# Softmax maxima kept in PSUM and turned to rows by VectorE, in an fp32 attention kernel

### Which function is being tuned?

```python
x = x + att(_gn(x), ...)          # _gn: 32 groups, over the whole input

# att(m):
m_norm = (m - mu) * lax.rsqrt(var + EPS) * ln_w + ln_b
q = _to_heads(m_norm @ wq.T, B, s, i, h, d)
k = _to_heads(m_norm @ wk.T, B, s, i, h, d)
v = _to_heads(m_norm @ wv.T, B, s, i, h, d)
gate = sigmoid(_to_heads(m_norm @ wg.T + bg, B, s, i, h, d))
...                               # q, k, v and gate times the mask
logits = einsum('bihqd,bihkd->bihqk', q, k) / sqrt(d)
logits = where(pair_mask, logits, -1e9)
attn = softmax(logits, axis=-1)
o = einsum('bihqk,bihkd->bihqd', attn, v)
o = o * gate * mv
o = o.transpose(...).reshape(B, i, s, h * d) @ wo.T + bo
```

### Which lines change?

The maxima are written to PSUM bank 5, beside the sums. VectorE splits them there, with the queries on the partitions, into a tile padded to 32 columns, and turns this to rows by its transpose of 32x32 squares, four instructions for each column. `run_shift` and its two TensorE transposes are gone. `run_sums` waits for the split rather than for the finished rows. The two DMAs of the rows now both wait for the last transpose. Besides, the odd column's reciprocal, its store and its load come sooner on VectorE, ScalarE and SyncE, and SyncE loads the mask of pair + 2 once the last `run_st` of the pair is done, rather than once q is drained.

```diff
+        max_parts = sb("max_parts", [P, NQ, SQUARE], F32R)      # SQUARE = 32
+        shift = sb("shift", [SQUARE, S], F32R)
-        m_psum = psum[0:NH, 5, P:P + S]
+        neg_max = psum[:, 5, P:P + NQ * NH].rearrange("p (q h) -> p q h", q=NQ)
...
             def body(pair, half, par, first, left):             # SyncE
+                if not first:
+                    load_rsum(2 * pair - 1, 1)
                 if not (isinstance(pair, int) and pair < 2):
                     store_out(pair - 2, par)
                 if left >= 1:
-                    stack_k(pair + 1, 1 - par, (0,))
-                if not first:
-                    load_rsum(2 * pair - 1, 1)
-                if left >= 1:
-                    stack_k(pair + 1, 1 - par, (1, 2, 3))
+                    stack_k(pair + 1, 1 - par, range(4))
...
-                    sp.wait_ge(s_drained["q"], 2 * pair + 6)
+                    sp.wait_ge(s_st, 8 * pair + 8)
                     load_mask(pair + 2, par)
                     stack_q(pair + 2, par)
...
             def send_shift(c, col, par):                        # ScalarE
-                for r, made in enumerate((s_hi["m"], s_shift)):
-                    act.wait_ge(made, c + 1)
+                act.wait_ge(s_shift, c + 1)
+                for r in range(2):
...
                 if not first:
                     og_hi(c - 2, 0)
+                    store_rsum(c - 1, 1)
                 exps(c, 1)
-                if not first:
-                    store_rsum(c - 1, 1)
...
             def split_shift(c):                                 # VectorE
-                dve.wait_ge(s_filled["m"], c + 1)
+                for h in range(2):
+                    dve.wait_ge(s_max[h], 4 * c + 4)
+                nc.vector.tensor_copy(max_parts[:, :, 0:NH], neg_max).then_inc(s_max_hi, 1)
+                dve.wait_ge(s_max_hi, c + 1)
+                nc.vector.tensor_tensor(max_parts[:, :, NH:2 * NH], neg_max, max_parts[:, :, 0:NH].bitcast(F32), ALU.subtract)\
+                         .then_inc(s_max_lo, 1)
                 if not (isinstance(c, int) and c == 0):
                     dve.wait_ge(s_shift_row, 32 * c)
-                nc.vector.tensor_copy(shift[:, 0, :], m_psum).then_inc(s_hi["m"], 1)
-                dve.wait_ge(s_hi["m"], c + 1)
-                nc.vector.tensor_tensor(shift[:, 1, :], m_psum, shift[:, 0, :].bitcast(F32), ALU.subtract)\
-                         .then_inc(s_shift, 1)
+                dve.wait_ge(s_max_lo, c + 1)
+                rows = shift[:, :].rearrange("h (q b t) -> h b q t", q=NQ, t=SQUARE)
+                for b in range(P // SQUARE):
+                    last = nc.vector.transpose(rows[:, b, :, :].bitcast(F32),
+                                               max_parts[SQUARE * b:SQUARE * (b + 1), :, :].bitcast(F32))
+                last.then_inc(s_shift, 1)
...
                 c = 2 * pair
+                if not first:
+                    reciprocal(c - 1)
                 maxes(c + 1, 0)
...
-                if not first:
-                    reciprocal(c - 1)
                 maxes(c + 1, 2)
...
-            def run_shift(c):                                   # TensorE, and its calls
-                pe.wait_ge(s_max[0], 4 * c + 4)
-                pe.wait_ge(s_max[1], 4 * c + 4)
-                if not (isinstance(c, int) and c < 2):
-                    pe.wait_ge(s_rsum, c - 1)
-                for q in range(NQ):
-                    last = nc.tensor.transpose(m_psum[:, q * P:(q + 1) * P], neg_max[:, q, :], ident[:, :])
-                last.then_inc(s_filled["m"], 1)
...
             def run_sums(c, more):
+                if more:
+                    pe.wait_ge(s_max_lo, c + 2)
                 if not (isinstance(c, int) and c == 0):
                     pe.wait_ge(s_rsum, c)
-                if more:
-                    pe.wait_ge(s_shift, c + 2)
```

More of the change, by code:

```diff
@@ L18 @@
 STAT_TOKENS = 32
+SQUARE = 32
 STAT_BUFFERS = 3
@@ L29 @@
         ("g", 0): 1, ("g", 1): 0, ("out", 0): 1, ("out", 1): 0}
-KINDS = ("zt", "q", "k", "v", "g", "out", "m")
+KINDS = ("zt", "q", "k", "v", "g", "out")
 PASSES = ((0, 0), (0, 1), (1, 0))
@@ L138, in build_msa @@
         gt = [sb(f"gt{b}", [P, NM, 2 * S]) for b in range(2)]
-        neg_max = sb("neg_max", [P, NQ, NH])
-        shift = sb("shift", [NH, 2, S], F32R)
+        max_parts = sb("max_parts", [P, NQ, SQUARE], F32R)
+        shift = sb("shift", [SQUARE, S], F32R)
         rsum = sb("rsum", [P, P])
@@ L202, in build_msa @@
         s_filled = {k: sem(f"s_{k}_filled") for k in KINDS}
-        s_hi = {k: sem(f"s_{k}_hi") for k in ("zt", "q", "k", "m")}
+        s_hi = {k: sem(f"s_{k}_hi") for k in ("zt", "q", "k")}
         s_drained = {k: sem(f"s_{k}_drained") for k in KINDS}
@@ L208, in build_msa @@
         s_max = [sem(f"s_max{h}") for h in range(2)]
+        s_max_hi = sem("s_max_hi")
+        s_max_lo = sem("s_max_lo")
         s_shift = sem("s_shift")
@@ L543, in send_shift @@
             def send_shift(c, col, par):
-                for r, made in enumerate((s_hi["m"], s_shift)):
-                    act.wait_ge(made, c + 1)
+                act.wait_ge(s_shift, c + 1)
+                for r in range(2):
                     dst = qs[par][SHIFT_ROW + r:SHIFT_ROW + r + 1, :, col * S:(col + 1) * S].bitcast(F32)
-                    act.dma_start(dst, shift[:, r, :].bitcast(F32)).then_inc(s_shift_row, 16)
+                    act.dma_start(dst, shift[NH * r:NH * (r + 1), :].bitcast(F32)).then_inc(s_shift_row, 16)
             def store_rsum(c, b):
@@ L805, in gate @@
                          .then_inc(s_og_raw, 1)
+            link(nc.vector.memset(max_parts[:, :, :].bitcast(F32), 0.0))
             dve.wait_ge(s_gn_scale_kept, 1)
@@ L1098, in _ @@
             run_sm(0, 0, 0, 0, 3)
-            run_shift(0)
             run_job("k", 0, 0, 1, 0)
@@ L1109, in body @@
                         run_job(kind, number, pair, 1, par)
-                run_shift(c + 1)
                 if not first:
```

### What did one profiled run look like?

One profiled execution on the slowest core, in us unless ns is written; L12 is line 12 of the kernel. 1 busy time (PEld: TensorE's weight loads), 2 busy tenths in 40 slices (PEclk: granted clock), 3 DMA queues, 4 the chain that ended last, 5 costly groups with the idle time before them and its releaser, 6 DMA issues.

```text
span 4039.0 us, 106083 instructions
## 1 busy us (share of the span) xinstructions
PE 3781.5 (94%) x37116; PEld 3231.9 (80%) x37116; DVE 3129.1 (77%) x6294; ACT 1850.6 (46%) x2332; POOL 3229.0 (80%) x2352
## 2 busy tenths in 40 slices
PE   1189999999999999999999999999999999999997
PEld 1178888888888888888888888888888888888886
DVE  8967777777777777777777777777777777777774
ACT  0034445444444444445444444444445444444443
POOL 1058888888888888888888888888888888888885
PEclk9999999999999999999999999999999999999998
DMA  9666666666666666676676666667666666666664
GB/s 414 284 158 185 175 191 182 182 192 172 190 178 187 189 175 190 175 191 182 179 193 173 189 179 186 190 172 191 176 191 183 178 190 175 191 178 186 190 164 121
DMA packets 439547, 764.18 MB, mean 189 GB/s; under 512 B 69964, under 2 KB 108748, under 8 KB 437452
## 3 DMA queue, kind: packets, MB, share of 16 engines
q1 hardware_dynamic: 393976, 741.93, 64.9%
q10 hardware_dynamic: 45536, 21.79, 2.1%
HBM read 272.44 MB, written 84.16 MB: 88 GB/s over the span
## 4 chain that ended last, share of the span: by engine, by line
PE 36%; SPq 31%; DMA 12%; DVE 7%; POOL 7%; issue 7%; DVEq 0%; ACT 0%; POOLq 0%; ACTq 0%
SPq L285 21%; PE psum L991 15%; DMA rsum_all<-rsum_rows 10%; SPq L293 6%; PE psum L1040 6%; PE psum L1012 6%; PE psum L1053 5%; POOL og_lo L472 3%; POOL og L468 3%; DVE gn_stats L692 3%; SPq L298 2%; DVE stage_q L774 2%; SPq L278 1%; PE psum L1068 1%; DMA xs<-in_x_dram 1%
## 5 line engine op out<-in xcount | busy, mean ns | idle before, releaser
L754 DVE TENSOR_REDUCE neg_max<-psum 128x2 f32<-128x512 f32 x2048 | 1308.9, 681 | 244.0 <-PE psum L1040 243.9
L480 POOL TENSOR_TENSOR key_sums<-probs 128x1024 f32<-128x1024 f32 x512 | 1226.2, 2395 | 293.7 <-ACT probs L540 292.0
L540 ACT ACTIVATE probs<-psum 128x1024 f32<-128x1024 f32 x1024 | 1050.1, 1025 | 609.7 <-PE psum L1053 608.7
L1040 PE MATMUL psum<-ks,qs 97*128 97x256 f32 x4096 | 665.4, 285 | 10.2 <-DMA ks<-stage_k 7.3
L1053 PE MATMUL psum<-qs,ks 99*128 99x256 f32 x4096 | 668.6, 286 | 5.5 <-ACT probs L540 3.7
L1040 PEld LDWEIGHTS psum<-ks,qs 97*128 97x128 f32 x4096 | 597.5, 191 | 63.2 <-issue 9.4
L1053 PEld LDWEIGHTS psum<-qs,ks 99*128 99x128 f32 x4096 | 563.3, 192 | 7.7 <-ACT probs L540 4.8
L1068 PE MATMUL psum<-probs,v 128*32 128x256 f32 x8192 | 498.5, 384 | 1.8 <-issue 1.8
L468 POOL TENSOR_TENSOR og<-og_raw,rsum_all 128x512 f32<-128x512 f32 x256 | 327.5, 1279 | 154.6 <-DMA rsum_all<-rsum_rows 148.3
L796 DVE RECIPROCAL rsum<-psum 128x128 f32<-128x128 f32 x256 | 243.7, 952 | 248.9 <-PE psum L1083 248.9
L472 POOL TENSOR_TENSOR og_lo<-og,og_hi 128x512 fp32r<-128x512 f32 x256 | 330.2, 1290 | 120.3 <-ACT og_hi L556 120.1
(11 more groups left out here) (138 smaller groups left out, 7923.1 us busy)
## 6 DMA issues: line engine op xcount, KB each, us to landing
qs<-stage_q SPq DMA_DIRECT2D x1536, 128.0 KB, 2.4
ks<-stage_k SPq DMA_DIRECT2D x1530, 128.0 KB, 2.7
xs<-in_x_dram SPq DMA_DIRECT2D x16, 4096.0 KB, 20.6
xt<-in_x_dram SPq DMA_DIRECT2D x128, 512.0 KB, 4.0
xb<-in_x_dram SPq DMA_DIRECT2D x128, 512.0 KB, 3.5
rsum_all<-rsum_rows SPq DMA_DIRECT2D x256, 256.0 KB, 3.1
out_dram<-xb SPq DMA_DIRECT2D x128, 512.0 KB, 2.9
rsum_rows<-rsum ACTq DMA_DIRECT2D x256, 64.0 KB, 2.4
```

Of the source, the lines that this page charges most:

```text
L480: nc.gpsimd.tensor_tensor(key_sums[:, m, :, :], probs[:, m, 0, :, :], probs[:, m, 1, :, :], ALU.add)\
L540: nc.scalar.activation(probs[:, unit // 2, unit % 2, :, :].rearrange("p g q -> p (g q)"), st_psum.rearrange("p b n -> p (b n)"), ACT.Exp). ...
L754: nc.vector.tensor_reduce(neg_max[:, :, unit + 4 * h], sm_psum[:, h, :].rearrange("p (q k) -> p q k", q=NQ), X, ALU.max, negate=True).then ...
L1040: last = nc.tensor.matmul(sm_psum[:, h, q * S:(q + 1) * S], qs[par][0:ROWS_MAX, head, col * S + q * P:col * S + (q + 1) * P], ks[par][0:RO ...
```

### How long did it take before?

| | before |
|---|---|
| median of three runs | 4037.26 us |
| profiled execution: its own time, its span | 4040.76 us, 4039.0 us |
| PE busy (matmuls) | 3781.5 us, 94% |
| DVE busy | 3129.1 us, 77% |
| POOL busy | 3229.0 us, 80% |
| ACT busy | 1850.6 us, 46% |
| granted TensorE clock, mean | 0.995 |
| DMA | 764.18 MB, 189 GB/s |

### What did the forecast say?

The prediction took TensorE's job order to bound the pairs. 4037 us minus 67 (transposes) minus 25 (og_lo wait) plus 13 (new wait for key sums) gave 3958 us, 8 times in 10 between 3925 and 3995 us.

### What happened to the run time?

New time over old: 0.9844, so faster.

The kernel after takes 3976.26 us (median of five runs, 3971.03 to 3978.38), against 4038.19 us before (five runs): ratio 0.9844, 95% interval 0.9831 to 0.9858, 62 us less. The profiled execution spans 3969.2 us. The time lies in the predicted range, 18 us above the predicted one.

The account below looks back on a forecast made before the run.

Parts of the forecast that it names:

- TensorE bounds the pairs: TensorE's fixed, almost gapless job order sets the 29.35 us period; what leaves it comes off, unless another chain takes over.
- The two transposes on TensorE: Two transposes per column leave TensorE's order: 0.26 us saved per column, 67 us over 256 columns.
- The wait of the odd output projection for GpSimd's og_lo: Odd column's output projection on TensorE: og_lo ready about 1 us sooner, saving 0.2 us per pair, 25 us.
- A give-back of 0.1 us per pair: Odd column's second half of sums on TensorE: a new wait for the key sums, costing 13 us in all.
- VectorE ... adds nothing. SyncE's order gets looser: VectorE's short operations replace two splits at no cost, as it idles 23%; SyncE's looser order got no size.
- The rival named: Transposes and reciprocal before the first maxima delay VectorE, 0.8 us more per pair, 4060 us; chance of slower 0.04.

### Why the time was nearly right and its reasons were not

The main cause of the outcome is the mask load on SyncE. Before, SyncE issued it after q was drained and ahead of the twelve loads of the q stack, in a fixed order, so that its 0.76 us of issuing and its wait delayed all twelve. That put the mask load into a ring, a chain of waits that comes back to its own start one pair later, and this ring set the time of a pair: drain of q, mask load, 12 issues of the q stack, store, 3 of the k stack, the row sums' load, GpSimd's two operations, the odd output projection, and TensorE's jobs back to the drain. Changing its wait alone, with every other part as before, took the kernel from 4040 to 3984 us, ratio 0.9861, and the stretch from the drain of q to the q stack's first load from 1.79 to 0.76 us. Putting the wait for the drain of q back in the whole change took the kernel to 4086 us, ratio 1.0118. As a table, ratios to the kernel before:

| | mask load late | mask load soon |
|---|---|---|
| neither part | 1 | 0.9861 |
| maxima turned by VectorE | 1.0096 | 0.9787 |
| row sums' moves | 1.0073 | not run |
| both | 1.0118 | 0.9844 |

Point by point:

- "TensorE bounds the pairs" was the step that failed. It was read from a TensorE almost without gaps (busy 2463 of 2500 us from 1000 to 3500 us, 98.5%), and from its single named wait of 0.4 us per pair. But that one wait closed a ring, and a ring needs no larger gap to bound: whatever is taken off TensorE outside it returns as wait at the same place. With the transposes off TensorE and the mask load late, the distance from the logits to the odd output projection grew from 1.06 to 1.47 us, and the kernel was 41 us slower, of which some 13 us are a second wait that this run had on SyncE. The chain of waits on the page before had it: TensorE 36%, SyncE's issues 31%, DMA 12%. With the mask load alone moved out, the chain of the steady stretch was all TensorE; after the whole change SyncE's issues are 4% of it.
- The two transposes on TensorE were priced at 0.26 us per column, 67 us in all. In the trace after, the even column gave 0.23 us, and the odd one 0.09 us, since there the product with the probabilities had to wait for VectorE's gating multiply, which ends at 2004.00 us where the first weights load at 2004.20 us. The transposes had filled that time before. Together they are 0.32 us per pair or 41 us. With the multiply one place earlier on VectorE the product came 0.12 us sooner, but 0.09 us of that returned in the two jobs behind it; the kernel took 3957 us rather than 3976 us, in part because the drain of q came 0.18 us sooner as well. With the multiply 0.48 us later (and the last exponential 0.48 us sooner) the product came 0.48 us later and the kernel took 4039 us. On top of the earlier mask load and without the row sums' moves, removing the transposes was worth some 30 us.
- The wait of the odd output projection for GpSimd's og_lo was priced at 0.2 us per pair, 25 us, and put down to the earlier reciprocal, store and load of the row sums. 0.37 us came off, 47 us, and the mask load alone gives the same 0.36 us. The moves were not needed, and cost 19 us: without them the kernel took 3958 us. They put the row sums' load ahead of all of the k stack, which lands just when the second logits need it; moved alone, without the rest of the change, they made the kernel 28 us slower.
- A give-back of 0.1 us per pair, 13 us, was expected where TensorE's sums wait for GpSimd's key sums. It did not show there: the distance from the sums to the next job is 1.01 us against 0.99 us, and the product before them is shorter by as much. The key sums did become a wait (12.1 us, 78 times) once the gating multiply came sooner. What was given back, some 0.13 us per pair, came at other places, the largest of them (0.06 us) the next column's second logits, which need the k stack.
- "VectorE ... adds nothing. SyncE's order gets looser" dismissed both what cost and what paid. From the start of the pair's last logits for the maxima to the drain of q it takes 3.73 us with VectorE's turn and 3.65 us with TensorE's transposes, so the new way is 0.08 us longer on the ring; SyncE's looser order was the gain.
- The rival named, a VectorE late in the dense part of the pair, was priced at 0.8 us per pair. At most a trace of it came: behind the second v projection the distance between the two logits is 0.50 us after, 0.48 us before, and 0.48 us again without the moves of the row sums. The other side was close, but by SyncE's ring: with the mask load late the changed kernel was 1.2% slower than before.

So the time was near by luck. The prediction forecast the change as if the ring were not there, and the change happened to open it, by a line that the sum had no term for. And two misses offset each other: the transposes gave 41 us rather than 67 us, the odd output projection 47 us rather than 25 us. With some 16 us lost elsewhere these make 72 us, where the two profiled executions lie 70 us apart (spans of 4039.0 and 3969.2 us) and the medians 62 us.

The Trainium skill, "DMA: Bandwidth & Descriptors", section "Issuing engines are not separate DMA queues", says that issuing from several engines saves only the sequencer's issue time, usually small against the DMA. Here the traces differ on "small": an issue of these loads of 128 KB takes 0.59 to 0.66 us, where 2.4 us (q) and 2.7 us (k) pass from issue to landing. The 24 of a pair took 15.5 us before (7.72 us for q, 7.73 us for k) of 29.56 us, and 15 of them were on the ring. The Trainium skill, "VectorE: DVE Perf Modes", section "The three transpose paths", says that VectorE transposes only blocks of 32 x 32; the trace agrees in form, with four instructions of 32x64 for a column, 233 ns each.

What stays open: why the three moves cost 19 us is shown only in part by where TensorE waits. With them the distance to the next column's second logits is 0.10 us longer, the one from there to the q projection 0.04 us longer and the one to the odd output projection 0.12 us shorter, and a pair takes 29.00 us rather than 28.93 us, which is some 9 us over all pairs. Which of the three moves does it was not tried. The moves with the mask load early, but with TensorE's transposes, were not run.

### What carries over to other kernels?

When an engine is busy for 98% of a steady stretch and has one small recurring wait, follow the chain of waits through one full turn before pricing anything: if it comes back to itself by way of other engines, that ring may set the period, and then only what shortens the ring counts, until another bound takes over. In an engine that issues DMAs in a fixed order, look first at small transfers that stand between a late signal and the long series behind it, and give each the earliest wait that its own data needs. And before removing work from an engine, ask what the next job on it also waits for: the removed work may have hidden it.

### What did the runs show of the hardware?

- VectorE's transpose of 32x64 fp32 takes 233 ns (231 to 239), four for a column 0.97 us; the two short operations on 128x16 from PSUM took 174 and 175 ns, where those on 8x256 had taken 412 and 411 ns (medians).
- A maximum over 128x512 took 688 ns with its result in PSUM and 681 ns with it in SBUF.
- A second wait on SyncE ahead of the mask load cost some 0.1 us: with both waits it took 1.89 and 1.90 us from the start of the drain of q to the first load of the q stack, with one 1.79 us.
- A wait of TensorE that the profile put down to ScalarE's exponential (ended 2003.86 us) was really that for VectorE's multiply, which ended at 2004.00 us, 0.20 us ahead of the first weight load. With the two ends 0.14 us apart, the name in the profile was the wrong one.
